# Alternating fp32 transposes with the matmuls of an int8 product on TensorE

## The edit

On TensorE the first transpose now follows the first matmul of the int8 product, the second follows the second, and so on; the last matmul signals the product, the last transpose the chunk. The two waits of the product stand ahead of its first matmul as before, the two waits of the chunk ahead of its first transpose, now behind one matmul. Slots without a chunk (the last ones) run the product alone as before, and so does everything ahead of the first slot. The other engines' programs are the same.

```diff
-            def turn_chunk(u, r):
+            def turn_block(u, r, j):
                 c = (r + 6) % GT
                 g = ((r + 6) // GT) % 2
-                wait(pe, xn_done, u + 6 - c + GT)
-                wait(pe, scan_done, u + 5)
+                if j == 0:
+                    wait(pe, xn_done, u + 6 - c + GT)
+                    wait(pe, scan_done, u + 5)
+                return pe.transpose(XT_ps[r % 2][:, j * P:(j + 1) * P], xn[:, g * GT + j, c * P:(c + 1) * P], ident[:, :])
+
+            def turn_chunk(u, r):
                 for j in range(GT):
-                    last = pe.transpose(XT_ps[r % 2][:, j * P:(j + 1) * P], xn[:, g * GT + j, c * P:(c + 1) * P], ident[:, :])
+                    last = turn_block(u, r, j)
                 last.then_inc(xT_done, 1)
...
-            def int8_product(u, r):
+            def int8_ready(u, r):
                 if isinstance(u, int) and u == -1:
                     pe.wait_ge(wq_ready, 1)
                     pe.wait_ge(rscale_ready, 1)
                 wait(pe, q_done, u + 2)
                 wait(pe, f1_done, u + 1)
+
+            def int8_part(u, r, c):
+                return pe.matmul(F_ps[:, :], qT[:, (r + 1) % GT, c * P:(c + 1) * P], wq[:, c, :],
+                                 start=(c == 0), stop=(c == HC - 1))
+
+            def int8_product(u, r):
+                int8_ready(u, r)
                 for c in range(HC):
-                    last = pe.matmul(F_ps[:, :], qT[:, (r + 1) % GT, c * P:(c + 1) * P], wq[:, c, :],
-                                     start=(c == 0), stop=(c == HC - 1))
+                    last = int8_part(u, r, c)
                 last.then_inc(F_done, 1)
+
+            def int8_product_and_turns(u, r):
+                int8_ready(u, r)
+                for c in range(HC):
+                    part = int8_part(u, r, c)
+                    if c == HC - 1:
+                        part.then_inc(F_done, 1)
+                    last = turn_block(u, r, c)
+                last.then_inc(xT_done, 1)
...
-                if live(u, 1) and not closing(u):
+                if live(u, 6):
+                    int8_product_and_turns(u, r)
+                elif live(u, 1) and not closing(u):
                     int8_product(u, r)
-                if live(u, 6):
-                    turn_chunk(u, r)
```

## The program it belongs to

```python
xn = _layernorm(x, axis=-1)
# mixer: prev is the state before each token
new_state = xt + state * d                     # d = exp(-exp(time_decay)), scanned over the sequence
v_in = x * time_mix_v + prev * (1.0 - time_mix_v)
r_in = x * time_mix_r + prev * (1.0 - time_mix_r)
v = jnp.einsum('bsh,oh->bso', v_in, Wv)
r = jax.nn.sigmoid(jnp.einsum('bsh,oh->bso', r_in, Wr))
s = r * jnp.einsum('bsh,oh->bso', v, Wo)
# int8 product, L0_ffn_rhs is 512 x 512
q_lhs = jnp.clip(jnp.round(lhs / lhs_scale), -INT8_MAX, INT8_MAX).astype(jnp.int8)
acc = jax.lax.dot_general(q_lhs, q_rhs, (((2,), (0,)), ((), ())), preferred_element_type=jnp.int32)
g = _silu(acc.astype(jnp.float32) * lhs_scale * rhs_scale)
x = x + s * g
```

## Baseline

| | us |
|---|---|
| time, median of 3 runs | 879.43 (879.18 to 879.61) |
| time of the profiled execution | 879.03 |
| its span | 877.2 |

### One profiled run, no edit

One profiled execution on the slowest core, in us unless ns is written; L12 is line 12 of the kernel. 1 busy time (PEld: TensorE's weight loads), 2 busy tenths in 40 slices (PEclk: granted clock), 3 DMA queues, 4 the chain that ended last, 5 costly groups with the idle time before them and its releaser, 6 DMA issues.

```text
span 877.2 us, 14293 instructions
## 1 busy us (share of the span) xinstructions
PE 855.2 (97%) x4189; PEld 424.9 (48%) x4189; DVE 810.5 (92%) x1253; ACT 716.5 (82%) x1175; POOL 684.9 (78%) x653
## 2 busy tenths in 40 slices
PE   3899999999999999999999999999999999999997
PEld 3444544544444445444454454544545445445443
DVE  6999999999999999999999999999999999998862
ACT  6878888888888888888888888888888888888862
POOL 1568878778888778887877878877888787788775
PEclk9999999999999999999999999999999999999999
DMA  9213333333333333333333333333333333332221
GB/s 326 64 40 118 103 102 100 99 108 96 96 108 100 108 97 96 106 102 102 98 99 108 102 91 107 102 108 101 92 107 102 101 102 96 108 90 61 67 62 59
DMA packets 108655, 88.38 MB, mean 101 GB/s; under 512 B 73804, under 2 KB 73816, under 8 KB 108632
## 3 DMA queue, kind: packets, MB, share of 16 engines
q1 hardware_dynamic: 108632, 88.12, 34.5%
HBM read 37.75 MB, written 33.55 MB: 81 GB/s over the span
## 4 chain that ended last, share of the span: by engine, by line
PE 94%; DVE 0%; issue 0%; DVEq 0%
PE VO_ps L358 13%; PE VO_ps L360 13%; PE VO_ps L359 13%; PE F_ps L370 13%; PE R_ps L360 13%; PE R_ps L359 12%; PE R_ps L358 12%; PE XT L296 6%; DVE gate L679 0%; DVE gate L671 0%; DVE x_sb L673 0%; DVEq L222 0%; DVEq L670 0%; DVE bn L638 0%
## 5 line engine op out<-in xcount | busy, mean ns | idle before, releaser
L823 POOL TENSOR_TENSOR gate<-gate 128x512 f32<-128x512 f32 x128 | 162.8, 1272 | 132.7 <-ACT gate L478 132.5
L358 PE MATMUL VO_ps<-wvo_hi,v_hi 128*128 128x512 f16 x512 | 194.1, 379 | 0.6 <-DVE wvo_lo L585 0.6
L358 PE MATMUL R_ps<-wr_hi,r_hi 128*128 128x512 f16 x512 | 194.0, 379 | 0.0
L359 PE MATMUL R_ps<-wr_lo,r_hi 128*128 128x512 f16 x512 | 194.0, 379 | 0.0
L360 PE MATMUL R_ps<-wr_hi,r_lo 128*128 128x512 f16 x512 | 194.0, 379 | 0.0
L359 PE MATMUL VO_ps<-wvo_lo,v_hi 128*128 128x512 f16 x512 | 194.0, 379 | 0.0
L360 PE MATMUL VO_ps<-wvo_hi,v_lo 128*128 128x512 f16 x512 | 194.0, 379 | 0.0
L608 DVE TENSOR_TENSOR_SCAN state<-decay,state,XT 128x512 f32<-128x512 f32 x128 | 163.0, 1273 | 23.6 <-ACT W L437 21.5
L827 POOL TENSOR_TENSOR gate<-gate 128x512 f32<-128x512 f32 x127 | 161.7, 1273 | 18.2
L797 POOL TENSOR_TENSOR r_lo<-r,r_hi 128x512 f16<-128x512 f32 x128 | 148.8, 1162 | 19.1 <-ACT r_hi L442 19.1
L832 POOL TENSOR_TENSOR x_sb<-x_sb,gate 128x512 f32<-128x512 f32 x127 | 161.7, 1273 | 0.3
(11 more groups left out here) (110 smaller groups left out, 1189.1 us busy)
## 6 DMA issues: line engine op xcount, KB each, us to landing
x_sb<-in_L_attn_x_dram SPq DMA_DIRECT2D x128, 256.0 KB, 2.7
out_dram<-x_sb SPq DMA_DIRECT2D x128, 256.0 KB, 2.3
yT<-y SPq DMA_TRANSPOSE x128, 2.5
gate<-in_L_attn_Wo_dram SPq DMA_DIRECT2D x1, 1024.0 KB, 7.3
wv_in<-in_L_attn_Wv_dram SPq DMA_DIRECT2D x1, 1024.0 KB, 9.7
gate<-in_L_attn_Wr_dram SPq DMA_DIRECT2D x1, 1024.0 KB, 11.8
rhs_in<-in_L_ffn_rhs_dram SPq DMA_DIRECT2D x1, 1024.0 KB, 13.8
mixrows<-n_L_attn_time_mix_v_dram SPq DMA_DIRECT2D x1, 2.0 KB
```

The costliest lines, as they stand in the source:

```text
L358: pe.matmul(bank[:, :], hi[:, g, c, cols], w_hi[:, c, :], start=(c == 0), stop=False)
L359: pe.matmul(bank[:, :], hi[:, g, c, cols], w_lo[:, c, :], start=False, stop=False)
L823: pool.tensor_tensor(sf[:, r % 2, :], sf[:, r % 2, :], f1[:, r % 2, :], ALU.mult).then_inc(silu_done, 1)
```

## Timing with the edit

The edit cost 1.3% of the run time.

| | us |
|---|---|
| time before, median | 879.48 (879.18 to 879.61) |
| time after, median of 4 runs | 890.78 (890.18 to 890.97) |
| ratio, 95% interval | 1.0129 (1.0117 to 1.0141) |
| span of the profiled execution, before and after | 877.2, 889.1 |

The alternating order is 11.3 us slower. The forecast was no change. Neither VectorE nor GpSimd got busier (809.7 and 685.3 us), ScalarE hardly (720.6), and TensorE's granted clock is full in both profiles (0.998 and 1.000).

What follows compares the result with a forecast made beforehand. The prediction took TensorE to bound the kernel where the change acts. Steps unchanged at 1.30 us a slot, the later product absorbed, start and tail untouched: sum about zero, so 879.4 us, range 878.2 to 881.2.

Steps and rivals of the forecast that it cites:

- alternating costs nothing in TensorE's steps: TensorE's eight int8 matmuls and transposes per slot: 4 x 0.215 + 4 x 0.11 = 1.30 us before and after, hand-overs without gaps.
- the later int8 product would be absorbed: Product ends 0.33 us later; VectorE's 0.36 us idle ahead of the scan was to absorb the delay, costing nothing.
- the waits of TensorE have room: PE never waited before a transpose over the middle 700 us; its waits on VectorE's results keep microseconds of slack.
- The slower case named in the prediction: Bf16 weight load not hidden behind a transpose: 3 x 0.10 x 123 = 37 us, 916 us; slower by over 0.2%: chance 0.14.

## Review

### Why the prediction was wrong

- **That alternating costs nothing in TensorE's steps was right.** The prediction read 0.215 us for an int8 matmul and 0.11 us for a transpose, saw both kinds of hand-over already without a gap, and forecast 1.30 us for the eight of a slot. In a slot without a wait the profile after has 1.30 us. With the old order put back in one slot of four and the rest alternating the kernel took 879.30 us, as before.
- **That the later int8 product would be absorbed was right.** The product reaches VectorE 0.3 us later; VectorE waits 0.32 us for it and then enters the scan without the idle time it had there. The kernel of 879.30 us, with the old order in one slot of four, has the later product in the other three.
- **The step that failed: that the waits of TensorE have room.** From the idle time of 0.0 us before the transposes the prediction concluded that only TensorE's steps can move the time. Of the waits it said that those on VectorE's results keep microseconds of slack, which the trace bears out: the scan that the moved wait asks for ended over 9 us before. It did not look at the other wait which the diff moves, for the rows that ScalarE normalises, and so put its cost at nothing. An idle time of 0.0 only says that the tile was not late. In the profile before, the last tile of a group is done at 432.82 and the weight load that needs it starts at 433.05; with the 0.13 us that the profile after shows between the two, the room was about 0.1 us. The new order asks 0.65 us sooner.
- **The main cause of the loss** is this wait: TensorE now asks for a normalised tile before ScalarE has finished it, in the 30 slots that turn the first chunk of a group, whose last tile ScalarE makes in the same slot. Such a slot is 0.37 us longer, and the 30 excesses add up to 11.3 us of 11.3. Alternating in these slots alone took 890.62 us; moving the chunk's waits alone, with nothing alternated, 889.28; alternating with the first transpose and its wait one int8 matmul later 884.06, and two later 879.41; and the alternation in full with the tile normalised about 1.4 us sooner in these slots 879.15, against 879.4 of the kernel before.
- **Why a wait for a transpose holds up matmuls that don't need it.** After the change, the second int8 matmul stands behind the first transpose in the program. It reads nothing of the tile, and in the slots that wait it started 439.21 - 438.51 = 0.70 us behind the first, against 0.33 in the others. The Trainium skill, PSUM — Partial Sum Buffer, section Engine vs sequencer instructions, says that matmuls start and complete in program order while a weight load can overlap those in flight. The trace agrees: that matmul started after the transpose that waited, by 0.16 us. In the old order the int8 matmuls ran ahead of the wait and covered the time until the tile was done; that cover of three matmuls is what the change gave up.
- **The slower case named in the prediction** was another one, a bf16 weight load of 0.10 us left bare behind three transposes of each slot, 37 us in all. The profile after shows that load under the transpose and no gap, so it did not occur. The true way to slower was in the diff: two waits now stand behind one matmul instead of four.

### What to carry to other kernels

When a change moves an instruction ahead in an engine's program, its waits move too: take each one, find in the trace when its releaser ends against the start of what it releases (on TensorE the weight load), in the tightest slot of the pattern and not in an average one, and compare that room with the distance moved. Zero idle time is no measure of room. And where an engine runs in order, put first the work whose operands are oldest; if the order must change, move the producer as far ahead as the consumer, which here made the loss vanish at no cost.

### What the runs showed of the hardware

- From the end of ScalarE's instruction to the start of the weight load that waited for it, 0.12 to 0.13 us passed (438.91 to 439.04 after the change, 435.52 to 435.64 with the wait one matmul later). In the last two of the 30 slots it was 0.05 us, and why is open.
- The price of being late was smaller than the lateness. The load came 0.53 us late and the slot grew by 0.37 us. Normally 425.88 - 425.55 = 0.33 us pass from the start of the load, which lies beside the first int8 matmul, to the start of the second; behind the wait it was 439.21 - 439.04 = 0.17 us, and 0.53 - (0.33 - 0.17) = 0.37. By then 0.53 us had passed since the int8 matmul ahead began, more than its step of 0.22 us; that this is why the load's own part is so short is an inference. With the first transpose two matmuls later the load came 0.10 us late, less than that 0.16, and the slot did not grow: 1.30 us from the first int8 matmul to R.
- Alternating 512-column bf16 matmuls with 128-column fp32 transposes, into two banks and within one accumulation, left both at their steps of 0.216 and 0.11 us. The Trainium skill, TensorE: Matmul & The Clock Gate, section Back-to-back issue gap, gives about 216 ns as the gap of a lone 512-column matmul at full clock and about 131 ns as the sustained spacing in a stream of weight loads and matmuls; this case's trace, a sustained stream with a weight load for every matmul, shows the 216 ns as the sustained step, and the measurement decides.
